# A positive mask for the last two source tiles of the first attention layer

## The chip, the core and the metric

The kernel runs on one core of a Trainium2 chip. The metric is device time in microseconds (us), lower is better. The engines meant below are TensorE (PE; its weight loads are shown as PEld), VectorE (DVE), ScalarE (ACT), GpSimd (POOL) and SyncE (SP, which issues most transfers). Each runs its own queue in order and they meet at semaphores.

## What is computed

The reference is four graph layers with residuals on 2048 nodes of 512 features; only layer 0 is touched. Its core, with 16 heads of 32 features:

```python
seq = (x @ W_seq).reshape(N, H, DH)
score1 = jnp.einsum('nhd,d->hn', seq, a1)
score2 = jnp.einsum('nhd,d->hn', seq, a2)
scores = leaky_relu(score1[:, :, None] + score2[:, None, :], negative_slope=0.2)
scores = scores + (1.0 - adj)[None, :, :] * MASK_VAL
attn = softmax(scores, axis=-1)
hidden = einsum('hij,jhd->ihd', attn, seq).reshape(N, D_IN)
```

A score is a sum of a target term and a source term, and the leaky ReLU has two branches. So the exponential of a score is a product of a target factor and a source factor, one pair of factors for a positive sum and one for a negative sum. The kernel needs, for each head, only the mask of edges with a negative sum, and multiplies masks by the scaled values.

## The kernel before

`attend(nc, k, i)` is the attention of layer i; `split` is true for layer 1 alone. In layer 0 a head works over `NT` = 16 source tiles c of 128 nodes, and in each over 16 target tiles t.

**Mask.** For head h and source tile c, `neg[:, c, :]` (128 x 2048 bytes) is made by a compare on ACT (line 739) or on DVE (line 786). Heads after the first are cut into `parts(h)` = 4 groups g of four source tiles; of these DVE compares 1, 1, 1 and 2 and ACT the others. Head 0 has 8 groups of two. When a group is compared, `cutting(h, g)` on DVE ands it with the adjacency `k.AT8` (line 796, as 32-bit words) and raises the semaphore `cut`. In layer 1, and there alone, line 799 then makes `pos`, the edges that are not in `neg`, by an exclusive or of `neg` and `AT8`, and raises `pos_made`; it first waits for its own `cut`.

**Products.** For each (c, t) PE does two products in layer 0: line 879 multiplies the whole adjacency `AT8` by `pair[0]`, 66 columns (high and low part of 33 scaled values); line 881 multiplies `neg` by `pair[1:3]`, 132 columns, of which the first 66 hold `-pair[0]` and take the negative edges out again, and the last 66 hold the negative branch's values. Layer 1 does four products of 66 columns (line 875). The sums over c stand in PSUM banks, three target tiles to a bank, six banks to a head out of eight.

**Order.** PE does head after head, c inside it, t inside c. It waits for `cut` before c = 0, 4, 8, 12 of each head (before every second c in head 0), and at c = 0 for `evicted`, which says that a bank of an earlier head is free. DVE's order is written out by hand. For each h from 1 on: compare group 0 of h; cut the last group of head h-1; compare and cut group 1 and group 0 of h (compare(h, 1), then cutting(h, 0)); `scale(h+1)`; `evict(h-1)` (line 807, six reads of PSUM banks, each waiting for `rows_done`, which PE raises at the end of a bank in c = 15); compare(h, 2), cutting(h, 1); `merge(h-1)`; compare(h, 3), cutting(h, 2); `low(h+1)` (lines 771 and 774). A compare also waits until PE has read the tile's old content (`tile_free`). ACT compares, and once per head does `hi` (line 731), which waits for `rows_done` of the head before last. SP loads one row of scores per head, gated by `cut`.

Of the kernel before, what the change touches and what calls it, by code (L numbers as in the profile page):

```python
# [17 lines left out]
ALU = mybir.AluOpType  # L18
# [3 lines left out]
F32, F16, BF16, U8, I8, I32 = dt.float32, dt.float16, dt.bfloat16, dt.uint8, dt.int8, dt.int32  # L22
FP8, FP8E3, FP8E5 = dt.float8e4, dt.float8e3, dt.float8e5
ds = bass.ds

P = 128
N, D = 2048, 512
NT = N // P
# [68 lines left out]
def scope(nc, ctx):  # L97

    def sb(name, shape, dtype):
        return ctx.enter_context(nc.sbuf_tensor(name, shape, dtype))  # L100

    def pb(name, shape, dtype=F32):
        return ctx.enter_context(nc.psum_tensor(name, shape, dtype))

    def sem(name):
        SEMS.append(nc.alloc_semaphore(name))
        return SEMS[-1]

    return sb, pb, sem
# [559 lines left out]
def attend(nc, k, i):  # L669
# [3 lines left out]
    W = DH + 1  # L673
    split = i == 1
# [9 lines left out]
    def parts(h):  # L684
        return FIRST if h == 0 else G

    def before(h):
        return 0 if h == 0 else FIRST + G * (h - 1)

    def tiles(h, g):  # L690
        n = NT // parts(h)
        return n * g, n * g + k.on_dve[i][h % 2][g] if h else n * g + 1, n * (g + 1)

    with ExitStack() as ctx:
        sb, pb, sem = scope(nc, ctx)
        neg = sb(f"neg{i}", [P, NT, N], U8)
        pos = sb(f"pos{i}", [P, NT, N], U8) if split else None
        abc, a_in = k.abc, k.a_in

        pair = [sb(f"pair{i}_{b}", [P, NT, S, 2, WP], F16) for b in range(2)]  # L700
        vf = sb(f"vf{i}", [P, NT, 2, WP], F32)
        raw = sb(f"raw{i}", [P, NT, SLOTS, W], F32)
        ps = pb(f"att_ps{i}", [P, 8, BANK])

        act_cmp, dve_cmp, cut, pos_made = (sem(f"{n}{i}") for n in ("act_cmp", "dve_cmp", "cut", "pos_made"))
# [12 lines left out]
        @block.sync  # L718
        def _(sp):
            for h in range(2, H):  # L720
                sp.wait_ge(cut, before(h - 1))
                sp.dma_start(abc[h % 2][:], k.a_dram[h:h + 1, :].to_broadcast([P, N])).then_inc(a_in[h % 2], 16)

        @block.scalar
        def _(act):
            def hi(h):

                act.wait_ge(v_scaled, h + 1)
                if h >= 2:
                    act.wait_ge(rows_done, BG * (h - 1))  # L730
                act.activation(pair[h % 2][:, :, 0:S:S - 1, 0, :], vf[:], ACT.Copy, scale=1.0 / LOW).then_inc(v_hi, 1)

            def compare(h, g):
                _, c1, c2 = tiles(h, g)
                if g == 0:
                    act.wait_ge(a_in[h % 2], k.a_loads[i] + 16 * (h // 2) + 16)
                for c in range(c1, c2):
                    tile_free(act, h, c)
                    last = act.activation(neg[:, c, :].bitcast(I8), abc[h % 2][:], ACT.Sign, bias=k.bc[:, 0, c, h:h + 1])  # L739
                last.then_inc(act_cmp, 1)  # L740

            for h in range(H):
                for g in range(parts(h)):
                    compare(h, g)
                    if h == 0 and g == 0:
                        hi(0)
                    if g == (5 if h == 0 else 2) and h + 1 < H:
                        hi(h + 1)

        @block.vector  # L750
        def _(dve):
            nb, at = neg[:].bitcast(I32), k.AT8[:].bitcast(I32)
# [37 lines left out]
            def cutting(h, g):  # L790
                c0, c1, c2 = tiles(h, g)
                sl = slice(c0, c2)
                if c1 > c0:
                    dve.wait_ge(dve_cmp, made[h, g])
                dve.wait_ge(act_cmp, before(h) + g + 1)
                dve.tensor_tensor(nb[:, sl], nb[:, sl], at[:, sl], ALU.bitwise_and).then_inc(cut, 1)  # L796
                if split:
                    dve.wait_ge(cut, before(h) + g + 1)
                    dve.tensor_tensor(pos[:].bitcast(I32)[:, sl], nb[:, sl], at[:, sl], ALU.bitwise_xor).then_inc(pos_made, 1)  # L799

            def evict(h):

                for b in range(BG):
                    ts = slice(TB * b, min(TB * b + TB, NT))
                    n = ts.stop - ts.start
                    dve.wait_ge(rows_done, BG * h + b + 1)
                    dve.tensor_tensor(raw[:, ts],  # L807
                                      ps[:, (BG * h + b) % 8, 0:n * CW_].rearrange("p (t s w) -> p t s w", t=n, s=SLOTS)[:, :, :, 0:W],
                                      k.rc[:, ts, 0:4:4 // SLOTS, h].unsqueeze(3).to_broadcast([P, n, SLOTS, W]), ALU.mult).then_inc(evicted, 1)
# [16 lines left out]
            for g in range(1, FIRST):  # L826
                cutting(0, g - 1)
                compare(0, g)
                if g == 4:
                    scale(1)  # L830
                if g == FIRST - 1:
                    low(1)
# [20 lines left out]
        @block.tensor  # L853
        def _(pe):
            for h in range(H):
                b = h % 2
                pe.wait_ge(v_hi, h + 1)
                pe.wait_ge(v_lo if split else v_made, h + 1)
                for c in range(NT):
                    n = NT // parts(h)  # L860
                    if c % n == 0:
                        pe.wait_ge(pos_made if split else cut, before(h) + c // n + 1)
                    for t in range(NT):
                        q, r = divmod(t, TB)
                        bank = (BG * h + q) % 8
                        if c == 0 and r == 0 and BG * h + q >= 8:

                            pe.wait_ge(evicted, BG * h + q - 7)
                        cols = slice(t * P, (t + 1) * P)
                        o = r * CW_  # L870
                        first, last_c = c == 0 and r == 0, c == NT - 1
                        if split:
                            for s, m in enumerate((pos, neg)):
                                for l, view in enumerate((FP8E3, FP8E5)):
                                    last = pe.matmul(ps[:, bank, o + s * WP:o + (s + 1) * WP], m[:, c, cols].bitcast(view),  # L875
                                                     pair[b][:, c, s, l, :], start=first and s == 0 and l == 0, stop=last_c,
                                                     skip_group_check=True)
                        else:
                            pe.matmul(ps[:, bank, o:o + 2 * W], k.AT8[:, c, cols].bitcast(FP8),  # L879
                                      pair[b][:, c, 0].rearrange("p l w -> p (l w)"), start=first, stop=last_c, skip_group_check=True)  # L880
                            last = pe.matmul(ps[:, bank, o:o + 4 * W], neg[:, c, cols].bitcast(FP8),  # L881
                                             pair[b][:, c, 1:3].rearrange("p s l w -> p (s l w)"), start=False, stop=last_c,
                                             skip_group_check=True)
                        if last_c and (r == TB - 1 or t == NT - 1):
                            last.then_inc(rows_done, 1)
                        elif t == NT - 1:
                            last.then_inc(tile_used, 1)
# [757 lines left out]
def program(nc, args, out):  # L1645
# [19 lines left out]
    with ExitStack() as ctx:  # L1665
# [22 lines left out]
        for i in range(2):  # L1688
            with ExitStack() as rows:
                sr = scope(nc, rows)[0]  # L1690
                k.X = sr(f"X_{i}", [P, NT, D], F32)
                k.arow, k.brow = sr(f"arow{i}", [HM, N], F32), sr(f"brow{i}", [HM, N], F32)
                if i == 0:
                    prepare(nc, k)
                else:
                    with ExitStack() as weight:
                        k.w1 = scope(nc, weight)[0]("w1", [P, KT, D], F32)
                        finish0(nc, k)
                        project(nc, k, i)
                factors(nc, k, i)  # L1700
            attend(nc, k, i)
# [35 lines left out]
```

## Time and profile before

| What | us |
|---|---|
| median of 3 runs (lowest, highest) | 1488.34 (1480.31, 1488.77) |
| the profiled execution, its own time | 1485.18 |
| its span, first to last instruction | 1483.4 |
| PE / DVE / ACT / POOL busy in the span | 1298.2 / 1051.5 / 808.0 / 123.1 |
| line 879, 4096 products of 66 columns, busy | 370.4 |
| line 881, 4096 products of 132 columns, busy | 370.9 |
| line 796, 104 cuts of both layers, busy | 220.5 |
| line 799, 36 exclusive ors of layer 1, busy | 74.0 |

The products of lines 879 and 881 alternate and overlap in PE's pipeline, so both groups show nearly the whole time of the stage as busy; what one pair takes is that time divided by 4096. The products of layer 0 start at 167.7 us and end at 542 us of the span. An average over the span mixes this stage with others, so the stage is read alone.

### The profile page before, as it was taken

What the parts mean: (1) busy time and instruction counts of PE and PEld (TensorE: products, weight loads), DVE (VectorE), ACT (ScalarE), POOL (GpSimd) and SP (SyncE); (2) the same over time, 40 slices, a digit from 0 to 9 for tenths busy, and PEclk for the clock granted to TensorE, in tenths of its full rate; (3) what the DMA queues carried; (4) which work ended last, traced back from release to release, by engine and by line L of the source; (5) the groups of instructions that cost most, each with busy time, mean ns of one, the idle gap of its engine ahead of it and who ended that gap; (6) DMA issues with size and microseconds to landing.
All of it is one profiled execution on the core that took longest, in us unless ns stands there. A gap on an engine that the chain in (4) does not pass through costs nothing. (4 is left out here: it accounts for less than half of the span.)

```text
span 1483.4 us, 42047 instructions
## 1 busy us (share of the span) xinstructions
PE 1298.2 (88%) x19088; PEld 949.9 (64%) x19096; DVE 1051.5 (71%) x1330; ACT 808.0 (54%) x666; POOL 123.1 (8%) x135
## 2 busy tenths in 40 slices
PE   4896499999999978858859999999598589999999
PEld 2554499999999963423339999999343234444444
DVE  7886899999999956976679988885665867212010
ACT  2552599999999901435557999892322723101000
POOL 1120300000000014200000000000210211000000
PEclk9997799999999988979979999999799899999999
DMA  9663011110111024032410001100700030000001
GB/s 340 223 218 116 1 60 43 47 60 31 60 39 51 31 81 170 28 128 92 163 74 32 32 33 34 58 4 4 269 1 0 1 114 1 1 0 0 36 35 42
DMA packets 33412, 102.08 MB, mean 69 GB/s; under 512 B 3528, under 2 KB 4424, under 8 KB 27976
## 3 DMA queue, kind: packets, MB, share of 16 engines
q1 hardware_dynamic: 30880, 91.17, 17.1%
q0 software_dynamic: 2368, 8.39, 1.6%
q8 instruction: 143, 2.34, 0.6%
q14 instruction: 21, 0.17, 0.0%
HBM read 78.39 MB, written 21.17 MB: 67 GB/s over the span
## 5 line engine op out<-in xcount | busy, mean ns | idle before, releaser
L739 ACT ACTIVATE neg<-abc,bc 128x2048 int8<-128x2048 f32 x282 | 536.8, 1998 | 18.9 <-PEq L570 17.5
L879 PE MATMUL att_ps<-pair,AT 128*128 128x66 f16 x4096 | 370.4, 192 | 21.6 <-DVE neg L796 21.4
L879 PEld LDWEIGHTS att_ps<-pair,AT 128*128 128x128 fp8e4 x4096 | 366.5, 98 | 26.0 <-issue 20.2
L881 PE MATMUL att_ps<-pair,neg 128*128 128x132 f16 x4096 | 370.9, 221 | 0.0
L881 PEld LDWEIGHTS att_ps<-pair,neg 128*128 128x128 fp8e4 x4096 | 367.9, 96 | 0.0
L875 PE MATMUL att_ps<-pair,pos 128*128 128x66 f16 x4096 | 262.8, 193 | 15.7 <-DVE pos L799 12.7
L875 PEld LDWEIGHTS att_ps<-pair,pos 128*128 128x128 fp8e3 (+1 forms) x4096 | 261.0, 97 | 16.6 <-issue 14.9
L875 PE MATMUL att_ps<-pair,neg 128*128 128x66 f16 x4096 | 262.8, 194 | 2.0 <-issue 2.0
L875 PEld LDWEIGHTS att_ps<-pair,neg 128*128 128x128 fp8e3 (+1 forms) x4096 | 261.1, 98 | 2.1 <-issue 1.9
L796 DVE TENSOR_TENSOR neg<-neg,AT 128x2048 int32<-128x2048 int32 (+1 forms) x104 | 220.5, 2121 | 0.3
L786 DVE TENSOR_SCALAR neg<-abc,bc 128x2048 uint8<-128x2048 f32 x102 | 129.3, 1280 | 0.0
L807 DVE TENSOR_TENSOR raw<-att_ps,rc 128x396 f32<-128x396 f32 (+1 forms) x144 | 64.0, 514 | 62.5 <-PE att_ps L875 41.9
L1523 PE MATMUL l_ps<-V,col 128*128 128x512 f16 x448 | 96.9, 379 | 0.0
L1523 PE MATMUL l_ps<-Y,col 128*128 128x512 f16 x448 | 96.9, 379 | 0.0
L1634 DVE SCALAR_TENSOR_TENSOR X<-l_ps,X 128x512 f32 x16 | 11.1, 692 | 97.7 <-PE l_ps L1523 87.0
L1523 PEld LDWEIGHTS l_ps<-V,col 128*128 128x128 fp8e4 x448 | 43.8, 98 | 52.9
L1523 PEld LDWEIGHTS l_ps<-Y,col 128*128 128x128 fp8e4 x448 | 43.8, 98 | 52.9
L799 DVE TENSOR_TENSOR pos<-neg,AT 128x2048 int32<-128x2048 int32 (+1 forms) x36 | 74.0, 2055 | 1.2
L980 PE MATMUL o_psO<-wout,o0T 128*128 128x512 f32 x128 | 64.0, 647 | 12.1 <-ACT o0T L1017 11.6
L543 PE MATMUL ppsV<-w,phT 128*128 128x512 f32 x128 | 61.8, 634 | 9.8 <-DVE phT L504 9.8
L1577 ACT ACTIVATE Y<-l_z 128x512 f32 x16 | 10.1, 631 | 96.1 <-DVE l_z L1626 96.1
L1523 PE MATMUL l_ps<-Q,col 128*128 128x512 bf16 x251 | 56.7, 386 | 4.4 <-POOL col L1497 4.2
(219 smaller groups left out, 1538.1 us busy)
## 6 DMA issues: line engine op xcount, KB each, us to landing
abc<-a_dram SPq DMA_DIRECT2D x24, 1024.0 KB, 4.7
X<-in_x SPq DMA_DIRECT2D x8, 1024.0 KB, 13.5
abc<-in_adj SPq DMA_DIRECT2D x8, 1024.0 KB, 7.9
stage<-in_adj SPq DMA_DIRECT2D x8, 1024.0 KB, 5.9
a_dram<-a POOLq DMA_DIRECT2D x16, 256.0 KB, 6.0
at_dram<-AT POOLq DMA_DIRECT2D x4, 1024.0 KB, 7.4
x_dram<-X SPq DMA_DIRECT2D x4, 1024.0 KB, 4.3
S<-a_dram SPq DMA_DIRECT2D x16, 256.0 KB, 4.0
```

The costliest lines, as they stand in the source:

```text
L543: last = pe.matmul(psV[s % 2][:], hT[b][:, f, s * P:(s + 1) * P], w[:, f, :], start=(f == 0), stop=(f == KT - 1))
L739: last = act.activation(neg[:, c, :].bitcast(I8), abc[h % 2][:], ACT.Sign, bias=k.bc[:, 0, c, h:h + 1])
L786: last = dve.tensor_scalar(neg[:, c, :], abc[h % 2][:], k.bc[:, 1, c, h:h + 1], EDGE, ALU.is_lt, ALU.mult)
L796: dve.tensor_tensor(nb[:, sl], nb[:, sl], at[:, sl], ALU.bitwise_and).then_inc(cut, 1)
L799: dve.tensor_tensor(pos[:].bitcast(I32)[:, sl], nb[:, sl], at[:, sl], ALU.bitwise_xor).then_inc(pos_made, 1)
L807: dve.tensor_tensor(raw[:, ts], ps[:, (BG * h + b) % 8, 0:n * CW_].rearrange("p (t s w) -> p t s w", t=n, s=SLOTS)[:, :, :, 0:W], k.rc[:, ...
L875: last = pe.matmul(ps[:, bank, o + s * WP:o + (s + 1) * WP], m[:, c, cols].bitcast(view), pair[b][:, c, s, l, :], start=first and s == 0 a ...
L879: pe.matmul(ps[:, bank, o:o + 2 * W], k.AT8[:, c, cols].bitcast(FP8), pair[b][:, c, 0].rearrange("p l w -> p (l w)"), start=first, stop=la ...
L881: last = pe.matmul(ps[:, bank, o:o + 4 * W], neg[:, c, cols].bitcast(FP8), pair[b][:, c, 1:3].rearrange("p s l w -> p (s l w)"), start=Fal ...
L980: last = pe.matmul(psO[s % 2][:], oT[s % 2][:, f, :], w[:, f, :], start=(f == 0), stop=(f == KT - 1))
L1523: last = pe.matmul(ps[:, bank, :], col[s % 2][:, c, :].bitcast(FP8), moving(c, m), start=(c == 0 and m == 0), stop=(c == NT - 1 and m == h ...
L1634: dve.scalar_tensor_tensor(x, ps[:, s, :], 1.0 / (EDGE_E4 * YS), x, ALU.mult, ALU.add).then_inc(taken, 1)
```

## The change

In layer 0 `pos` now exists too, for the last two source tiles (c = 14, 15) alone: `X0` is 14 there. After the cut of a head's last group, which ends at c = 15, DVE waits for `cut` and makes `pos` for these two tiles by one exclusive or (128 x 1024 words). PE waits for `pos_made` at c = 14 of each head. For c = 14 and 15 it multiplies `pos` by `pair[0]`, 66 columns, and `neg` by `pair[2]`, 66 columns, where it did 66 and 132. The other fourteen source tiles keep the old form. Layer 1 has `X0` = 0 and stays as it was. Nothing is moved.

```diff
         neg = sb(f"neg{i}", [P, NT, N], U8)
-        pos = sb(f"pos{i}", [P, NT, N], U8) if split else None
+        X0 = 0 if split else NT - 2
+        pos = sb(f"pos{i}", [P, NT - X0, N], U8)
         abc, a_in = k.abc, k.a_in
...
                     dve.tensor_tensor(pos[:].bitcast(I32)[:, sl], nb[:, sl], at[:, sl], ALU.bitwise_xor).then_inc(pos_made, 1)
+                elif c2 == NT:
+                    dve.wait_ge(cut, before(h) + g + 1)
+                    dve.tensor_tensor(pos[:].bitcast(I32), nb[:, X0:NT], at[:, X0:NT], ALU.bitwise_xor).then_inc(pos_made, 1)
...
                         pe.wait_ge(pos_made if split else cut, before(h) + c // n + 1)
+                    if not split and c == X0:
+                        pe.wait_ge(pos_made, h + 1)
...
+                        elif c >= X0:
+                            pe.matmul(ps[:, bank, o:o + 2 * W], pos[:, c - X0, cols].bitcast(FP8),
+                                      pair[b][:, c, 0].rearrange("p l w -> p (l w)"), start=False, stop=last_c, skip_group_check=True)
+                            last = pe.matmul(ps[:, bank, o + 2 * W:o + 4 * W], neg[:, c, cols].bitcast(FP8),
+                                             pair[b][:, c, 2].rearrange("p l w -> p (l w)"), start=False, stop=last_c,
+                                             skip_group_check=True)
                         else:
```

## Rows read from the trace of the kernel before

**Rows 1.** Page: busy us (share of span) and instructions of each engine.

```profile
PE 1298.2 (88%) x19088; PEld 949.9 (64%) x19096; DVE 1051.5 (71%) x1330; ACT 808.0 (54%) x666; POOL 123.1 (8%) x135
```

**Rows 2.** Windows, heads 2 to 14: length; busy of PE, PEld, DVE, ACT, POOL; PEclk; DMA.

```profile
213.00:518.00 305.00, 302.83 (x6738) 300.88 (x6735) 291.88 (x301) 293.27 (x162) 0.00 (x0) 1.00 0.13 46
```

**Rows 3.** Groups by line and shape, same stretch: busy us, mean ns, idle before.

```profile
L879 PE MATMUL att_ps<-pair,AT 128*128 128x66 f16 x3369 | 302.4, 192 | 2.2 <-DVE neg L796 2.2
```

**Rows 4.** Waits, same stretch: waiting line, releaser, us in total, times, longest.

```profile
DVE raw L807 <- PE att_ps L881: 12.2, 14, 2.0
ACT pair L731 <- PE att_ps L881: 11.7, 10, 1.3
```

**Rows 5.** DVE timeline of one head: start us, us, line, operation [idle before].

```profile
309.13 2.68 DVE L807 TENSOR_TENSOR raw<-att_ps,rc 128x396 f32<-128x396 f32 x6 [0.78 <-PE att_ps L881]
...
319.51 2.28 DVE L796 TENSOR_TENSOR neg<-neg,AT 128x2048 int32<-128x2048 int32 x1
321.72 1.32 DVE L771 SCALAR_TENSOR_TENSOR pair<-pair,vf 128x528 f16<-128x528 f16 x2
...
324.62 2.29 DVE L796 TENSOR_TENSOR neg<-neg,AT 128x2048 int32<-128x2048 int32 x1
326.82 1.28 DVE L786 TENSOR_SCALAR neg<-abc,bc 128x2048 uint8<-128x2048 f32 x1
328.01 2.29 DVE L796 TENSOR_TENSOR neg<-neg,AT 128x2048 int32<-128x2048 int32 x1
...
332.34 2.68 DVE L807 TENSOR_TENSOR raw<-att_ps,rc 128x396 f32<-128x396 f32 x6 [0.80 <-PE att_ps L881]
```

**Rows 6.** PEld timeline, first weight load of source tile 8 of that head.

```profile
321.85 0.10 PEld L879 LDWEIGHTS att_ps<-pair,AT 128*128 128x128 fp8e4 x1 [0.32 <-DVE neg L796]
```

**Rows 7.** ACT timeline of that head: the one `hi`.

```profile
333.56 1.13 ACT L731 ACTIVATE pair<-vf 128x1056 f16<-128x1056 f32 x1 [1.26 <-PE att_ps L881]
```

**Rows 8.** DVE timeline: the evictions of heads 0, 13, 14 and 15.

```profile
193.16 2.67 DVE L807 TENSOR_TENSOR raw<-att_ps,rc 128x396 f32<-128x396 f32 x6
...
494.71 2.68 DVE L807 TENSOR_TENSOR raw<-att_ps,rc 128x396 f32<-128x396 f32 x6 [0.78 <-PE att_ps L881]
...
517.92 2.68 DVE L807 TENSOR_TENSOR raw<-att_ps,rc 128x396 f32<-128x396 f32 x6 [2.04 <-PE att_ps L881]
...
541.11 2.68 DVE L807 TENSOR_TENSOR raw<-att_ps,rc 128x396 f32<-128x396 f32 x6 [8.33 <-PE att_ps L881]
```

**Rows 9.** DVE timeline: cuts of 1024 words, in layer 0, then in layer 1.

```profile
177.25 1.22 DVE L796 TENSOR_TENSOR neg<-neg,AT 128x1024 int32<-128x1024 int32 x1
178.39 1.28 DVE L786 TENSOR_SCALAR neg<-abc,bc 128x2048 uint8<-128x2048 f32 x1
...
769.61 1.22 DVE L796 TENSOR_TENSOR neg<-neg,AT 128x1024 int32<-128x1024 int32 x1
770.87 1.22 DVE L799 TENSOR_TENSOR pos<-neg,AT 128x1024 int32<-128x1024 int32 x1
772.01 1.28 DVE L786 TENSOR_SCALAR neg<-abc,bc 128x2048 uint8<-128x2048 f32 x1
```

**Rows 10.** Groups by line: layer 1's products of 66 columns.

```profile
L875 PE MATMUL att_ps<-pair,pos 128*128 128x66 f16 x4096 | 262.8, 193 | 15.7 <-DVE pos L799 12.7
L875 PE MATMUL att_ps<-pair,neg 128*128 128x66 f16 x4096 | 262.8, 194 | 2.0 <-issue 2.0
```

**Rows 11.** Windows around the start of layer 0 and in layer 1, columns as Rows 2.

```profile
170.00:173.00 3.00, 3.00 (x40) 3.00 (x38) 2.97 (x3) 3.00 (x3) 0.00 (x0) 0.50 0.00 0
173.00:176.00 3.00, 3.00 (x70) 3.00 (x68) 2.97 (x3) 1.03 (x1) 0.00 (x0) 1.00 0.02 5
...
806.00:812.00 6.00, 4.06 (x115) 3.70 (x112) 6.00 (x10) 6.00 (x4) 0.00 (x0) 1.00 0.02 4
```

**Rows 12.** Waits around the first eviction, 192 to 198 us.

```profile
PEld att_ps L879 <- DVE raw L807: 0.8, 4, 0.2
```

## The prediction

> **What bounds the kernel now.** I read the busy times first, then the stage that the change touches by its windows and waits, then one head in the timelines of DVE, PE and ACT. Over the whole span PE is busy 88% and DVE 71% [rows 1], which suggests that taking columns from PE pays. In the stage itself the picture is another: in the 305 us of heads 2 to 14 PE is busy 302.83, DVE 291.88 and ACT 293.27 [rows 2]. All three are nearly full, so an edit that takes from one and gives to another must be followed through the waits. DVE waits there 12.2 us for products, 14 times; 2.04 of this is head 14, which leaves 10.2 over 13 heads, 0.78 each [rows 4, 8]. ACT waits for PE too, about 1.2 us a head [rows 4, 7]. PE waits little, 2.2 us in all by its group [rows 3].
>
> One head shows how these waits hang together. From one eviction to the next are 332.34 - 309.13 = 23.21 us [rows 5]; over heads 0 to 13 it is (494.71 - 193.16) / 13 = 23.20 [rows 8]. The first part, from the eviction of head h-1 to the end of cutting(h, 2), is DVE's own work: 319.51 + 2.28 - 309.13 = 12.66 us [rows 5]. There the path forks. PE was waiting for just this cut: source tile 8 starts at 321.85 [rows 6], and PE has eight source tiles to go before head h is whole. DVE goes on with `low`, the last cut, the next head's first two compares and first cut, and `scale`. Both branches end in the eviction of head h, at 332.34: PE's is 332.34 - 321.79 = 10.55 us long, DVE's 0.80 shorter, 9.75, because the eviction stood idle for 0.80 [rows 5]. So the period is 12.66 + 10.55 = 23.21, set by DVE in its first part and by PE in its second. DVE's spare time is only the 0.80 of the second.
>
> **The change part by part.** All of it lies in the second part, after the fork.
>
> *PE's branch gets shorter.* A pair of 66 and 132 columns now takes 302.4 / 3369 = 89.8 ns [rows 3], a source tile of 16 pairs 1.44 us. A pair of 66 and 66 isn't in layer 0. Layer 1 has it, with other readings of the mask bytes: 262.8 us for 4096 such pairs, 64.2 ns [rows 10]. I take that; the bounds are 64.2 and no gain, 89.8. The gain is 25.6 ns a pair, 16 x 25.6 = 0.41 us at tile 14, and at tile 15 three pairs, 0.08, until the first bank is whole and the eviction may start. PE's branch becomes 10.55 - 0.49 = 10.06. (Over a whole head PE saves 32 x 25.6 = 0.82 us.)
>
> *DVE's branch gets longer.* One exclusive or of 128 x 1024 words per head, behind a wait for the cut in front of it. Layer 1 shows just this sequence: cut at 769.61, exclusive or at 770.87, next instruction at 772.01, so 2.40 us for both. Without it a cut of this size lets the next instruction start after 178.39 - 177.25 = 1.14 [rows 9]. The addition is 2.40 - 1.14 = 1.26: 1.14 for the operation and 0.12 because the next instruction may not start while the cut drains. I take 1.26; without the wait's price it would be 1.14, and nothing at all is excluded, since the engine is in order and has 0.80 to spare. DVE's branch becomes 9.75 + 1.26 = 11.01.
>
> The Trainium skill ("VectorE: DVE Perf Modes", section "The DRAIN you can't avoid") says that a semaphore between chained Vector operations costs nothing extra, since the pipeline drains in any case. The rows differ by 0.12 us [rows 9]: the next start after a cut comes 1.14 later without a wait and 1.26 with one. By the page the addition would be 1.14 and the sum below +4.7 us rather than +6.4.
>
> *The fork's later end changes sides.* Before, PE was later by 0.80; now DVE is, by 11.01 - 10.06 = 0.95. The eviction finds its bank whole, DVE has no wait left, and the period is 12.66 + 11.01 = 23.67, 0.47 more than 23.20.
>
> *What stands behind the new waits.* Behind DVE's wait are the exclusive or, compare(h+1, 1), cutting(h+1, 0), `scale` and the eviction; PE waits for the cut and the eviction. That cut would end at 328.01 + 2.29 + 1.26 = 331.56 on the clock of the old trace; PE reaches tile 0 of the next head a tile after 321.85 + 7 x 1.44 = 331.93, less 0.82, at 332.55: 1.0 to spare [rows 3, 5, 6]. The eviction, now later than the products, holds PE at tile 0, where banks come free one by one. Head 1 of the old trace has that, 0.8 us in four waits [rows 12]. It costs nothing while PE is back at tile 8 before cutting(h, 2): the last of tile 0 ends some 2.2 us after the eviction's start (four of its six reads at 2.68 / 6, then PE's last bank), seven tiles later it is 12.3, and the cut comes at 12.66. Were PE late by more than the 0.95 it would begin to cost. PE's new wait at tile 14 is covered: the exclusive or ends at 324.62 + 2.32 + 1.22 = 328.16, while tile 14 starts at 321.85 + 6 x 1.44 = 330.49 [rows 5, 6, 9]. ACT keeps its wait of 1.26 [rows 7] and gets more room. No transfer is added, and SP's loads follow `cut` as before. Layer 1 is untouched.
>
> *The sum.* Head 0: its eviction stood behind DVE alone (no idle before 193.16), so it comes 1.26 later. Heads 1 to 13: 13 x 0.47 = 6.1. Heads 14 and 15: DVE has less left to do there (it stood idle 2.04 and 8.33 before these evictions [rows 8]; for head 14, 10.55 - 2.04 + 1.26 = 9.77 is under 10.06), so PE's branch sets the end and each gains 0.49: -1.0. In all +1.26 + 6.1 - 1.0 = +6.4 us at the end of layer 0, and what follows is shifted by it. On the profiled execution's own 1485.18 that is 1491.6. This run lies 3.2 under the median, 1488.34, on which the same sum gives 1494.7; that is my figure, 0.4% slower. The bounds: an exclusive or of 1.14 gives 1.14 + 13 x 0.35 - 1.0 = +4.7; no gain on PE gives 1.26 + 6.1 = +7.4.
>
> **The rivals.**
>
> *PE's saving shows after all (faster).* If DVE's addition hid in its 0.80 of spare time, PE would set the pace and save up to 0.82 a head: 16 x 0.82 = 13.1, 1475.2 us, 0.9% faster. For it speaks PE at 302.83 of 305 [rows 2]. Against it: the addition must be under 10.06 - 9.75 = 0.31 us for the whole PE branch's gain to show, and under 0.80 for any, while the same instruction takes 1.14 at the least [rows 9].
>
> *PE's clock falls (slower).* PE now stands still for 23.67 - 22.2 (256 pairs at 89.8 ns less 0.82) = 1.5 us a head, mostly at tile 0 and before tile 8, where it stood 0.3. At the start of the layer PE ran at a granted clock of 0.50, 1.2 GHz, after an idle stretch: 40 products in 3 us against 70 at 1.00 [rows 11]; 30 / 70 of 3 us is 1.3 us lost per such stretch. It decides once PE loses over 0.95 in its branch. One stretch a head makes that branch 11.35, 0.34 over DVE's: 13 x 0.34 = 4.4 more, 1499; two make it 12.6, 21 more, 1516. Against it: in layer 1 PE stood still 1.9 of 6 us, and the clock stayed at 1.00, 2.4 GHz [rows 11].
>
> **How the numbers follow.** The forecast has 0.82: its terms are rows of the same instructions, and it needs no PE figure but for two heads. The faster rival has 0.07, the slower 0.08, and 0.03 stays for what I don't see. The range is 1485 to 1501: below, the smallest sum on the lowest of the runs shown, 1480.31 + 4.7; above, the largest on the highest, 1488.77 + 7.4 = 1496, and up to one slow stretch a head. About 1% is what a measurement of this kernel can tell from no change. Slower by over 1% (from 1503.2) takes most of the slower rival and a little of the spread of runs, 0.08; faster by over 1% (under 1473.5) a part of the first rival, 0.03; within 1% is 0.89.
>
> **What would show it.** Right: 16 exclusive ors of about 1.22 us, a period between evictions of 23.67, no idle before the evictions of heads 1 to 13, PE waiting at tile 0 for line 807 in every head, the granted clock at 1.00, the pair at tiles 14 and 15 near 64 ns, the last eviction near 547.5. Wrong: evictions still waiting for PE with a shorter period (the exclusive or is cheaper than in layer 1), or a clock under 1.00 within the layer, or a period over 23.8 with idle DVE, which would mean a wait that I didn't follow.

## The result and the profile after

The changed kernel takes 1490.82 us (median of 20 runs, 1486.97 to 1492.88) against 1485.59 us (20 runs, 1480.31 to 1489.04) for the kernel before, measured together: ratio 1.0034, 95% interval 1.0023 to 1.0045. That is 5.2 us slower, where +6.4 was forecast. The forecast's figure, 1494.7, stood on the median of the three runs shown before, 1488.34, which the larger set puts at 1485.59. The profiled execution took 1490.16 us by its own time, 5.0 more than the one before.

The windows of heads 2 to 14, same columns as [rows 2]:

```profile
213.00:518.00 305.00, 294.93 (x6631) 285.22 (x6628) 303.69 (x312) 288.34 (x159) 0.00 (x0) 1.00 0.13 47
```

The busiest engine has changed: DVE went from 291.88 to 303.69 of 305 us, PE from 302.83 to 294.93. PE's granted clock is still 1.00. The waits of the same stretch, beside [rows 4]:

```profile
ACT pair L732 <- DVE vf L761: 16.7, 11, 1.6
PEld att_ps L891 <- DVE raw L811: 12.7, 52, 0.4
PEld att_ps L891 <- DVE neg L797: 7.1, 13, 0.6
```

DVE's 12.2 us of waiting for products are gone, and everything that waits now waits for DVE: PE at tile 0 for banks (line 811 is the eviction), four times in each of 13 heads, and for a cut (line 797) once in each; ACT's `hi` for the scaled values. The DVE timeline of one head, beside [rows 5]:

```profile
311.88 2.67 DVE L811 TENSOR_TENSOR raw<-att_ps,rc 128x396 f32<-128x396 f32 x6
...
322.25 2.28 DVE L797 TENSOR_TENSOR neg<-neg,AT 128x2048 int32<-128x2048 int32 x1
324.45 1.32 DVE L772 SCALAR_TENSOR_TENSOR pair<-pair,vf 128x528 f16<-128x528 f16 x2
...
327.35 2.29 DVE L797 TENSOR_TENSOR neg<-neg,AT 128x2048 int32<-128x2048 int32 x1
329.67 1.23 DVE L803 TENSOR_TENSOR pos<-neg,AT 128x1024 int32<-128x1024 int32 x1
330.81 1.28 DVE L787 TENSOR_SCALAR neg<-abc,bc 128x2048 uint8<-128x2048 f32 x1
...
335.35 0.19 DVE L761 COPY vf<-cc 128x32 f32<-128x32 f32 x1
335.44 2.67 DVE L811 TENSOR_TENSOR raw<-att_ps,rc 128x396 f32<-128x396 f32 x6
```

From one eviction to the next are 335.44 - 311.88 = 23.56 us, and none of the evictions here has idle time in front of it. The first part, to the end of the cut at 322.25 + 2.28 = 324.53, is 12.65, as before (12.66). The second, from there to the next eviction, is 10.91. The start of the layer in the kernel before:

```profile
161.57 1.23 DVE L758 TENSOR_TENSOR vf<-V,cc 128x1024 f32<-128x1024 f32 x1 [5.76 <-PEq L570]
```

The same in the changed kernel, with the evictions of heads 0, 13, 14 and 15, beside [rows 8]:

```profile
161.22 1.23 DVE L759 TENSOR_TENSOR vf<-V,cc 128x1024 f32<-128x1024 f32 x1 [5.76 <-PEq L570]
...
194.07 2.67 DVE L811 TENSOR_TENSOR raw<-att_ps,rc 128x396 f32<-128x396 f32 x6
...
500.38 2.67 DVE L811 TENSOR_TENSOR raw<-att_ps,rc 128x396 f32<-128x396 f32 x6
...
510.75 2.28 DVE L797 TENSOR_TENSOR neg<-neg,AT 128x2048 int32<-128x2048 int32 x1
...
523.01 2.68 DVE L811 TENSOR_TENSOR raw<-att_ps,rc 128x396 f32<-128x396 f32 x6 [0.21 <-PE att_ps L887]
...
545.63 2.68 DVE L811 TENSOR_TENSOR raw<-att_ps,rc 128x396 f32<-128x396 f32 x6 [6.50 <-PE att_ps L887]
```

From the first scaling to the last eviction the layer takes 545.63 - 161.22 = 384.41 us; before it took 541.11 - 161.57 = 379.54. So nearly all of the 5.0 us that the profiled execution lost, +4.87, is in this stage. It splits as the prediction split it: head 0 +1.26 (32.85 against 31.59), heads 1 to 13 13 x (23.562 - 23.196) = +4.76, heads 14 and 15 45.25 - 46.40 = -1.15.

### The profile page after: what moved, and what is told of

Its sections match the earlier page's. It is cut to its first block and busy times, and to the rows that moved or that the text cites. A ratio compares the mean times of both kernels' runs of the same rounds, so it can differ in the third digit from the quotient of the medians.

```text
span 1488.4 us, 42072 instructions
## 1 busy us (share of the span) xinstructions
PE 1293.9 (87%) x19096; PEld 937.3 (63%) x19096; DVE 1070.2 (72%) x1346; ACT 808.1 (54%) x666; POOL 122.1 (8%) x135
## 5 line engine op out<-in xcount | busy, mean ns | idle before, releaser
L891 PE MATMUL att_ps<-pair,AT 128*128 128x66 f16 x3584 | 332.3, 193 | 31.6 <-DVE neg L797 25.6
L891 PEld LDWEIGHTS att_ps<-pair,AT 128*128 128x128 fp8e4 x3584 | 318.7, 98 | 43.9 <-issue 21.3
L893 PE MATMUL att_ps<-pair,neg 128*128 128x132 f16 x3584 | 334.3, 222 | 0.0
L893 PEld LDWEIGHTS att_ps<-pair,neg 128*128 128x128 fp8e4 x3584 | 322.7, 96 | 0.0
L308 PE MATMUL v_ps<-w,hT 128*128 128x512 f32 x128 | 61.0, 622 | 0.0
```

Source lines behind the costliest of these rows:

```text
L308: last = pe.matmul(psV[b][:], hT[b][:, f, :], w[:, f, :], start=(f == 0), stop=(f == KT - 1))
```

## The experiments

The theory under test (the fork): after cutting(h, 2) PE and DVE run two branches to the same eviction, and the longer one sets the period. The ratios below carry the spread of whole executions (1479 to 1492 us for the kernel before). The layer's length from the first scaling to the last eviction is far steadier: for each of three kernels that were run and profiled twice it came out within 0.1 us of itself. What lies outside the layer took 1100.8 to 1109.2 us in the profiled executions, and differed by 3.8 us between the two of one kernel (the balance alone). So each experiment is read by the layer's length, with the ratio beside it. The edits shown are to the changed kernel, cut down to what matters.

| Kernel | layer, us | against before | period, heads 1 to 13 | heads 14 + 15 | ratio (95% interval) |
|---|---|---|---|---|---|
| before | 379.54 | | 23.20 | 46.40 | |
| changed | 384.41 | +4.87 | 23.56 | 45.25 | 1.0034 (1.0023 to 1.0045) |
| exclusive or alone | 385.58 | +6.04 | 23.57 | 46.39 | 1.0030 (1.0011 to 1.0050) |
| products alone | 371.00 | -8.54 | 22.63 | 45.26 | 0.9944 (0.9927 to 0.9961) |
| late exclusive or | 382.70 | +3.16 | 23.44 | 45.26 | 1.0050, again 1.0030 (1.0015 to 1.0044) |
| one tile | 378.97 | -0.57 | 23.11 | 46.21 | 1.0004 (0.9984 to 1.0025) |
| three tiles | 391.57 | +12.03 | 24.09 | 45.03 | 1.0080 (1.0057 to 1.0103) |
| mask on GpSimd | 398.11 | +18.57 | 24.46 | 46.42 | 1.0106 (1.0072 to 1.0140) |
| late and balanced | 373.66 | -5.88 | 22.79 | 44.67 | 0.9954, again 0.9970 (0.9957 to 0.9983) |
| balance alone | 376.66 | -2.88 | 23.00 | 46.07 | 0.9954, again 0.9983 (0.9967 to 0.9999) |

### The exclusive or alone

```diff
-                        elif c >= X0:
+                        elif False:
```

> The exclusive or of the change and PE's wait for it stay; the products of all sixteen source tiles are the old ones, 66 and 132 columns. Fork theory: after cutting(h, 2) DVE's branch is 9.65 + 1.26 = 10.91 us, PE's stays 10.55, so the period of heads 1 to 13 is 12.65 + 10.91 = 23.56 as in the changed kernel, and heads 14 and 15 gain nothing: +1.26 + 13 x 0.37 = +6.0 us against before, ratio 1.0040, and evictions of heads 1 to 13 without idle time. Rival, that PE sets the pace everywhere and the loss comes from the new form of the products: 0 us, ratio 1.000, evictions that still wait for PE. Rival, that DVE was the bound all along and all its work counts in full: 16 x 1.26 = +20 us, ratio 1.0136.

Measured: layer +6.04 us, ratio 1.0030. Two evictions in DVE's timeline (heads 1 and 2):

```profile
220.89 2.68 DVE L811 TENSOR_TENSOR raw<-att_ps,rc 128x396 f32<-128x396 f32 x6
244.46 2.67 DVE L811 TENSOR_TENSOR raw<-att_ps,rc 128x396 f32<-128x396 f32 x6
```

23.57 apart, without idle time: the period of the changed kernel to 0.01, though PE has none of the shorter products. In heads 1 to 13 PE's saving is therefore worth nothing once the exclusive or is there; it counts in heads 14 and 15 alone (46.39 against 45.25). DVE's addition doesn't count in full either (+20 would have).

### The products alone

```diff
-                    if not split and c == X0:
-                        pe.wait_ge(pos_made, h + 1)
...
-                            pe.matmul(ps[:, bank, o:o + 2 * W], pos[:, c - X0, cols].bitcast(FP8),
+                            pe.matmul(ps[:, bank, o:o + 2 * W], k.AT8[:, c, cols].bitcast(FP8),
```

The exclusive or on DVE is taken out as well.

> No exclusive or. The products of source tiles 14 and 15 are the changed ones, 66 and 66 columns, with the whole adjacency where the positive mask stood, so the negative edges of these two tiles stay in the positive branch: that part of the computation is wrong, the work of every engine but DVE's exclusive or is that of the change. Fork theory: PE's branch 9.98 us against DVE's 9.65, period 12.65 + 9.98 = 22.63, that is 13 x -0.57 = -7.4, heads 14 and 15 -1.15: -8.5 us against before, ratio 0.9943, evictions still idle some 0.2 to 0.3 us. Rival, that the new products cost: +5 us, ratio 1.003. Rival, that DVE's queue alone sets the pace: 0 us.

Measured: layer -8.54 us, ratio 0.9944. Evictions of heads 4 and 5:

```profile
285.70 2.68 DVE L808 TENSOR_TENSOR raw<-att_ps,rc 128x396 f32<-128x396 f32 x6 [0.23 <-PE att_ps L882]
308.33 2.68 DVE L808 TENSOR_TENSOR raw<-att_ps,rc 128x396 f32<-128x396 f32 x6 [0.21 <-PE att_ps L882]
```

The period is 22.63 and PE still sets it, by 0.33 (9.98 against 9.65; an idle column shows some 0.2 of that, for a reason given further on). So the shorter products are worth 0.57 a head by themselves, and with nothing else in the way they would show. Adding the two halves, +6.04 - 8.54 = -2.5, doesn't give the change's +4.87: of two branches only the longer one counts.

### The exclusive or one instruction later

```diff
                 if h < H:
                     compare(h, 1)
+                if not split:
+                    positive(h - 1)
+                if h < H:
                     cutting(h, 0)
```

`positive(h)` holds the same wait and the same operation as the change has in `cutting`.

> The changed kernel with the exclusive or one instruction later in DVE's order, behind compare(h+1, 1), so that the cut which it waits for has drained. Fork theory with a wait's price of 0.12 us: the addition is 1.14, DVE's branch 10.79, the period 23.44; +1.14 + 13 x 0.24 - 1.15 = +3.2 us against before, ratio 1.0021, 1.7 us under the changed kernel. If the wait costs nothing: the period stays 23.56, +5 us, ratio 1.0033. The Trainium skill (VectorE: DVE Perf Modes, The DRAIN you can't avoid) says that a semaphore between chained operations costs nothing extra. PE's wait at tile 14 stays covered either way, by 1.2 us.

Measured: layer +3.16 us, period 23.44, both as worked out with a price of 0.12 for the wait. The cut, now followed by a compare, in DVE's timeline:

```profile
231.06 2.28 DVE L797 TENSOR_TENSOR neg<-neg,AT 128x2048 int32<-128x2048 int32 x1
233.26 1.28 DVE L787 TENSOR_SCALAR neg<-abc,bc 128x2048 uint8<-128x2048 f32 x1
234.46 1.22 DVE L804 TENSOR_TENSOR pos<-neg,AT 128x1024 int32<-128x1024 int32 x1
235.60 2.28 DVE L797 TENSOR_TENSOR neg<-neg,AT 128x2048 int32<-128x2048 int32 x1
```

After the cut the next instruction starts 2.20 later, where in the changed kernel it starts 2.32 later (327.35 to 329.67); the exclusive or takes 1.14 in both. The ratio of the runs, 1.0050 (1.0025 to 1.0075), was higher than this, so the kernel was run once more, on another occasion:

> The late exclusive or, once more, on the same chip as the other two. By the layer in its profile it costs 3.2 us, ratio 1.0021; by the ratio of the runs above 1.005 (1.0025 to 1.0075). If the wait's price is real, the layer is again 382.7 us long from its first scaling to its last eviction and the ratio lies near 1.002.

The layer was 382.66 us, the ratio 1.0030 (1.0015 to 1.0044). The layer's length carries the verdict: the wait costs 0.12 us in this place. Runs alone could not have told it.

### One tile, three tiles

```diff
-        X0 = 0 if split else NT - 2
+        X0 = 0 if split else NT - 1
```

> The change for the last source tile alone (X0 = 15): an exclusive or of 512 words. By the slope of the 1024-word form (1.14 us, of which 1024 / 0.96 GHz would be nearly all) it takes some 0.61 and 0.12 for the wait, 0.73. Fork theory: DVE's branch 9.65 + 0.73 = 10.38, PE's 10.55 - 0.15 = 10.40; the period is 12.65 + 10.40 = 23.05, a little under 23.20: +0.7 - 13 x 0.15 - 0.3 = -1.5 us against before, ratio 0.999; the exclusive or is nearly free since it lies within DVE's spare 0.88. Rival, that DVE's addition counts in proportion (half of the change): +2.5 us, ratio 1.0017. Rival, all of DVE's work counts in full: 16 x 0.73 = +12 us, ratio 1.008.

Measured: layer -0.57 us, ratio 1.0004, period 23.11. So an exclusive or of 512 words is free in heads 1 to 13: it fits in DVE's spare time and PE sets the period, which heads 14 and 15 show too, at 23.11 and 23.10. No idle time shows before these evictions, yet PE holds them by a little:

```profile
332.42 0.19 DVE L761 COPY vf<-cc 128x32 f32<-128x32 f32 x1
332.59 2.68 DVE L811 TENSOR_TENSOR raw<-att_ps,rc 128x396 f32<-128x396 f32 x6
```

This eviction starts 0.02 before the end of the copy; the one of the changed kernel at 335.44, which nothing holds, starts 0.10 before it. The expected -1.5 gave PE 0.15 a head; it got 0.09. With `NT - 3`:

> The change for the last three source tiles (X0 = 13): one exclusive or of 1536 words per head. From the measured additions of 512 words (0.81 us: period 23.11 with DVE at its limit) and 1024 words (1.26) the next 512 cost 0.5, so 1.80. Fork theory: DVE's branch 9.65 + 1.80 = 11.45, the period 24.10; head 14 is then set by DVE too, 22.8; head 15 by PE, 22.2: +1.8 + 13 x 0.90 - 1.4 = +12.1 us against before, ratio 1.008. Rival, that PE's saving (1.0 us a head here) begins to count: under +5 us, ratio under 1.003.

Measured: layer +12.03 us, ratio 1.0080, period 24.09. One exclusive or of 1536 words and the next eviction:

```profile
335.03 1.76 DVE L803 TENSOR_TENSOR pos<-neg,AT 128x1536 int32<-128x1536 int32 x1
...
341.33 2.67 DVE L811 TENSOR_TENSOR raw<-att_ps,rc 128x396 f32<-128x396 f32 x6
```

Above DVE's spare time each further tile costs 0.53 a head, the whole price of its words on DVE, although it gives PE another 0.45 (head 15, which PE sets: 22.17 against 22.62). The 0.81 for 512 words in that expectation was a misreading of the run before: its period was PE's and not DVE's. The sum didn't hang on it.

### The mask on GpSimd

GpSimd has nothing to do in this stage [rows 2].

```diff
+        @block.gpsimd
+        def _(pool):
+            ...
+                for h in range(H):
+                    pool.wait_ge(cut, before(h) + parts(h))
+                    for c in range(X0, NT):
+                        pool.tensor_tensor(pb32[:, c - X0], at[:, c], nb[:, c], ALU.add).then_inc(pos_made, 1)
```

> The mask of the last two source tiles is made on GpSimd, tile by tile, two operations of 512 words per head, and DVE has none of it. An integer sum stands in for the exclusive or, an operation that this kernel already runs on GpSimd, so the weights of these two tiles are wrong; the traffic and the waits are those of a mask. If GpSimd works beside DVE without touching it: DVE's branch 9.65, PE's 9.98, period 22.63, -8.5 us, ratio 0.994. If the two share a way to memory and the one blocks the other: in the kernel before, the one operation on GpSimd took 11.40 us for 2560 words, and of these 6.03 while DVE's operation of 5632 words ran undisturbed; 5.4 us for 2560 words by itself gives 1.1 us for 512, and DVE would lose about 2.2 us a head: DVE's branch 11.85, period 24.5, +15 to +20 us, ratio 1.010 to 1.013. The Trainium skill (SBUF - State Buffer, Who interferes with whom) states the second.

Measured: layer +18.57 us, ratio 1.0106, period 24.46. From the timelines, GpSimd's two operations and what DVE did meanwhile:

```profile
312.35 5.52 POOL L861 TENSOR_TENSOR pos<-AT,neg 128x512 int32<-128x512 int32 x2 [18.93 <-DVE neg L797]
```

```profile
312.19 1.28 DVE L787 TENSOR_SCALAR neg<-abc,bc 128x2048 uint8<-128x2048 f32 x1
313.38 3.37 DVE L797 TENSOR_TENSOR neg<-neg,AT 128x2048 int32<-128x2048 int32 x1
316.68 2.28 DVE L759 TENSOR_TENSOR vf<-V,cc 128x1024 f32<-128x1024 f32 x1
```

The cut takes 3.37 instead of 2.28 and the scaling 2.28 instead of 1.22: 1.09 and 1.06 more, with GpSimd's two operations beside them. The period grows by the same 2.15 over DVE's free 22.30 (12.65 + 9.65). Work on the idle engine is paid for on DVE, and more dearly than the 1.26 of DVE's own exclusive or. The Trainium skill (SBUF — State Buffer, "Who interferes with whom") says that a Vector instruction with two SBUF inputs contends with a GpSimd instruction that reads SBUF. The stretched rows agree with it: the cut and the scaling have two inputs, and the compare at 312.19, with one tensor input, kept its 1.28 beside GpSimd's first operation.

There is a second cost. GpSimd's 5.52 us make the masks late for PE:

```profile
PEld att_ps L891 <- POOL pos L861: 13.7, 12, 1.2
```

```profile
514.57 2.66 DVE L808 TENSOR_TENSOR raw<-att_ps,rc 128x396 f32<-128x396 f32 x6
...
538.37 2.68 DVE L808 TENSOR_TENSOR raw<-att_ps,rc 128x396 f32<-128x396 f32 x6 [1.57 <-PE att_ps L893]
```

Head 14, which PE sets, takes 538.37 - 514.57 = 23.80, more than the 23.20 before. So with masks as late as this PE's branch would have lost time even beside an unhindered DVE; how fast GpSimd is alone was not measured.

### A version that beats both, and its parts

The late exclusive or, and a part of DVE's compares given to ACT, which waited 16.7 us in the stretch:

```diff
-    k.on_dve = (((1, 1, 1, 2), (1, 1, 1, 2)), ((0, 0, 0, 1), (0, 0, 1, 1)))
+    k.on_dve = (((1, 1, 1, 2), (1, 1, 1, 1)), ((0, 0, 0, 1), (0, 0, 1, 1)))
```

> A version meant to beat both: the changed kernel with the exclusive or behind compare(h+1, 1), and in every second head DVE compares one source tile fewer, ACT one more (on_dve (1, 1, 1, 1) for odd heads). DVE's cycle is 12.65 + 10.79 = 23.44 in even heads and 1.2 less in odd heads, 22.84 in the mean; ACT's is 11 x 1.90 + 1.0 = 21.9 and 23.8, mean 22.87; PE's loop 22.63. Fork theory with ACT as a third party: the period is 22.9 in the mean, 13 x -0.3 + 1.14 - 1.15 = -3.9 us against before, ratio 0.9974. Rival, that ACT's longer heads don't average out, since its one wait per head ties it to DVE: odd heads 23.8, the mean near 23.5, +4 us, ratio 1.003.

Measured: layer -5.88 us, 1480.70 us, ratio 0.9954 (0.9937 to 0.9971). Evictions and the stretch:

```profile
287.76 2.67 DVE L812 TENSOR_TENSOR raw<-att_ps,rc 128x396 f32<-128x396 f32 x6
...
310.00 2.67 DVE L812 TENSOR_TENSOR raw<-att_ps,rc 128x396 f32<-128x396 f32 x6
...
333.43 2.67 DVE L812 TENSOR_TENSOR raw<-att_ps,rc 128x396 f32<-128x396 f32 x6
```

```profile
213.00:518.00 305.00, 300.55 (x6862) 294.14 (x6859) 303.77 (x316) 305.00 (x168) 0.00 (x0) 1.00 0.14 48
```

The periods alternate, 22.24 and 23.43, and average 22.79: DVE's short and long heads. ACT is busy all the time, with no wait left, so its long heads do average out. The balance without the change:

> The kernel before with the other half of the better version alone: in odd heads DVE compares one source tile fewer and ACT one more; no positive mask, no new products. Fork theory: in odd heads DVE's first part is 11.45 instead of 12.65, so PE's own rate decides: 256 pairs at 89.8 ns = 23.0 a head against 23.20, which had 0.3 of waiting in it every head; at most 13 x -0.2 = -2.6 us, ratio 0.998 to 1.000. So most of the better version's -5.9 us needs the shorter products. Rival, that the gain is the balance of DVE and ACT and the products add nothing: -5.9 us, ratio 0.996.

Measured: layer -2.88 us, mean period 23.00. The evictions show how that mean comes about, and one line of the waits:

```profile
287.32 2.68 DVE L807 TENSOR_TENSOR raw<-att_ps,rc 128x396 f32<-128x396 f32 x6 [0.80 <-PE att_ps L881]
...
310.18 2.68 DVE L807 TENSOR_TENSOR raw<-att_ps,rc 128x396 f32<-128x396 f32 x6 [1.47 <-PE att_ps L881]
...
333.38 2.68 DVE L807 TENSOR_TENSOR raw<-att_ps,rc 128x396 f32<-128x396 f32 x6 [0.80 <-PE att_ps L881]
```

```profile
PEld att_ps L879 <- DVE neg L796: 2.3, 7, 0.3
```

The periods alternate. In the heads at 23.20 PE waits for a cut as before (7 waits in the 13 heads of the stretch); in those at 22.86 it doesn't, and PE's own rate sets them: 22.86 / 256 = 89.3 ns a pair. So the expected mean of 23.0, one rate for all heads, was met by a mixture of 22.86 and 23.20 (and 22.62 in head 1), which is luck. It also shows what the products do in the better version: its short heads, 22.24, are below the 22.86 that PE needs with the old products. The ratio of the balance alone came out lower than its layer, 0.9954 (0.9937 to 0.9971), as low as the better version's, so both were run again side by side:

> The balance of DVE and ACT alone, once more, beside the better version on one chip. In the profile above the layer got 2.9 us shorter, as the fork theory had it (-2.6), while the ratio of the runs was 0.9954, -6.8 us. If the layer says the truth: ratio near 0.998, and 3 us slower than the better version. If the ratio does: 0.9954 again, and as fast as the better version.

> The better version, once more, beside the balance alone. By the layer in its profile: -5.9 us, ratio 0.996, 3 us faster than the balance alone. Rival, that the products add nothing to the balance: the two agree within 1 us.

The layers were 376.62 and 373.76 us, 2.9 apart as in the first profiles; the ratios 0.9983 (0.9967 to 0.9999) and 0.9970 (0.9957 to 0.9983). By the layer the change's products carry 3 us of the better version's gain, which the balance alone doesn't have; the intervals of the ratios overlap, so whole runs don't show this difference. What made the balance's first ratio lower by 0.3% than its layer explains is open.

## Why the prediction held, point by point

*The period changes hands from PE to DVE.* Held: no idle time before the evictions of heads 1 to 13, PE waiting instead, and the exclusive or alone gives the same period.

*The exclusive or adds 1.26 us a head.* Held: from the cut at 327.35 to the compare at 330.81 are 3.46, against 2.20 without it [rows 5]. Head 0, which DVE alone sets, came 1.26 later too. By the Trainium skill ("VectorE: DVE Perf Modes", "The DRAIN you can't avoid") a semaphore between chained operations costs nothing extra, which would have made it 1.14; the late exclusive or shows the wait's 0.12. The same section says that a next operation which isn't held starts earlier, and that agrees with these rows. The total of +4.87 lies nearer to the +4.7 of a free wait than to +6.4, but not for that reason: two other terms were too large, the branches of PE and DVE below.

*A pair of 66 and 66 columns takes 64.2 ns, from layer 1.* This term was mis-sized: it is 60. The group of the new products over the stretch seems to confirm 64, but the starts of the first and the last pair of a head (tiles 14 and 15 of head 14) don't:

```profile
L885 PE MATMUL att_ps<-pair,pos 128*128 128x66 f16 x416 | 26.8, 192 | 0.0
```

```profile
521.67 0.19 PE L885 MATMUL att_ps<-pair,pos 128*128 128x66 f16 x1
...
523.53 0.19 PE L885 MATMUL att_ps<-pair,pos 128*128 128x66 f16 x1
```

26.8 / 416 = 64.4 ns, but the 416 pairs stand in 13 bursts of 32, and the busy time counts the 0.19 of each burst's last product whole. From the first to the last of a burst are 31 pairs in 523.53 - 521.67 = 1.86 us, 60 ns each. With the forecast's 19 pairs a saving of 89.8 - 60 = 29.8 ns gives 0.57, where 0.49 was forecast. PE's branch was forecast at 10.06. In head 14, which it sets, it is 523.01 - (510.75 + 2.28) = 9.98. So heads 14 and 15 gave 1.15, not 1.0.

*DVE's branch is 9.75 without and 11.01 with the exclusive or.* This term was mis-sized by 0.10: it is 10.91, and it was 9.65 before. The prediction took DVE's spare time from the idle time before the eviction, 0.80 [rows 5]. That idle time is counted from the end of the instruction in front, which in the kernel before was

```profile
331.35 0.19 DVE L760 COPY vf<-cc 128x32 f32<-128x32 f32 x1
```

An eviction that isn't held starts 0.10 before that end, 335.44 against 335.35 + 0.19; before, it could have started at 331.44 and started at 332.34, which is 0.90 of spare time. So 0.10 of it doesn't appear as idle. The period was forecast at 23.67 and came out at 23.56, and 13 x 0.11 = 1.4 is nearly the whole difference between +6.4 forecast for the layer and +4.87.

*PE's hold at tile 0 costs nothing.* Held: 12.7 us of it, and PE still stood before the cut of group 2 in each head (7.1 us in 13 waits). *The new wait at tile 14 is covered.* Held: no wait for line 803 appears.

*ACT keeps its wait of 1.26 for the last products.* Only roughly so: it waits 16.7 / 11 = 1.5 us, and for DVE's scaled values instead of for PE. It cost nothing here, and became the room that the better version uses.

*The rivals.* The faster one, PE's saving showing, needed an exclusive or below the spare time: with one tile it is there (-0.57), with two it isn't. The slower one is ruled out by the granted clock, which stayed at 1.00 in the stretch while PE was busy 7.9 us less (302.83 to 294.93).

## What to carry to other kernels

When three engines are all over 95% busy, an edit that moves work from one to another is worth what the waits allow. Find where the paths part and meet, add the edit to each branch, and take the longer; here PE's saving of 0.57 and DVE's addition of 1.26 made 0.36, neither the one nor the difference. Size the moved work to the spare time of the engine that gets it, and then look at the engine which has begun to wait.

An idle column understates spare time by as much as unhindered instructions overlap. Busy time divided by count overstates the spacing of products that run in short bursts; their starts give it. And work on an idle engine isn't free if it slows another one's instructions.

## What the runs showed of the hardware that was not expected

The size of GpSimd's effect was worked out beforehand, its form was not known: DVE's cut went from 2.28 to 3.37 us and its scaling from 1.22 to 2.28, while the engine showed no idle time. A timeline of DVE that is busy throughout can thus hold time that another engine took. And stage lengths repeat far better than runs do: 0.1 us in some 380 for a kernel profiled twice, against some 10 us between the runs of one kernel.
